# Attention pass of a four-layer graph network: gate products on ScalarE, landing waits on TensorE, product and row sum in one VectorE operation

## The chip, the cores and the metric

The kernel runs on one core of a Trainium2 chip. The metric is the device time of one execution in microseconds (us); less is better. The times of the kernel before are 6523.26, 6523.32 and 6528.59 us, median 6523.32.

## The reference

Four graph layers run one after the other over 6250 nodes of 128 features and 106250 edges that are sorted by destination. The change touches the first alone, a gated attention:

```python
q = x[dst] @ Wq.T
k = x[src] @ Wk.T
v = x[src] @ Wv.T
logits = jnp.sum(q * k, axis=-1, keepdims=True) / np.sqrt(D)
msg = jax.nn.sigmoid(logits) * v
agg = jax.ops.segment_sum(msg, dst, num_segments=N)
```

An output projection, a residual and layer norms follow. The other layers are a softmax attention, a GIN layer and two relational layers.

## The kernel before

**Items.** Edges are cut into tiles of 128 (831 of them), nodes into 49 blocks of 128. An item is one tile against one block; a tile that crosses a block boundary makes two items, so there are 880. Four items are a unit, and there are 220 units. The query table `own` holds x·(WqᵀWk)/√D for every node, and Wv and Wo are folded into a later product, so an edge needs only its gathered source row.

**What one unit costs in the attention pass.** VectorE writes the one-hot membership of the four items (`member`, line 752, bf16). TensorE turns it (L841), ScalarE copies the turned form out of PSUM (L789), and TensorE multiplies it with the blocks' query rows (`queries`, L849), which gives a query row for each edge. VectorE multiplies that with the gathered source rows, four operations (`products`, L813), and sums each row with one reduction over all four items (`logits`, L820). ScalarE takes the sigmoid (L794). VectorE multiplies the membership with the gate (`gates`, L825). TensorE multiplies gated membership and gathered rows (`sums`, L858), and VectorE adds the four results to the blocks' accumulators (`add_sums`, L878), each add behind the one before it.

**Order on each engine.** Every engine has a software pipeline written out by hand over steps n, and everything in a step is in program order. VectorE: first add of unit n-4, member of n, second add, products of n-2, third add, logits of n-2, fourth add, gates of n-2. TensorE: turn of n, queries of n-1, sums of n-3. ScalarE: copy of n-2, sigmoid of n-3. The steady part is a hardware loop over four steps.

**Numbers from memory.** Which block an item belongs to, which of the 64 ring slots holds its tile, and how many tile units must have landed are rows of a table. The sequencer of an engine loads them into registers: block numbers at L699, slots at L734, the landing count at L741, which is followed by a comparison of the loaded value with its bounds and then by a wait on the semaphore `landed`. In this pass VectorE's products wait for the landing; in the later sum passes (`sum_items`) TensorE does, with the same helper.

**Gathers.** GpSimd issues one indirect DMA of 128 rows for each tile (L719) into a ring of 64 tiles. From the 17th tile unit on, unit v is gathered once the sums of v-3 units are done (L715). SP turns the landings into the semaphore `landed` (L729).

Of the kernel before, what the change touches and what calls it, by code (L numbers as in the profile page):

```python
# [4 lines left out]
P = 128  # L5
# [3 lines left out]
ALU = mybir.AluOpType  # L9
ACT = mybir.ActivationFunctionType  # L10
AX = mybir.AxisListType

D = 128
# [9 lines left out]
UNIT = 4  # L23
RING = 4
# [28 lines left out]
def after(eng, sem, u, back=0, per=1, upto=None):  # L53

    value = u.at(per, (upto if upto is not None else per) - back * per)
    if isinstance(value, int) and value <= 0:
        return
    eng.wait_ge(sem, value)  # L58


def pipeline(eng, total, per, longest, step, peel=2):


    full = total // per
    for n in range(peel * per):
        step(Step(n // per, n % per, per))
    with eng.Fori(peel, full) as i:
        for s in range(per):
            step(Step(i, s, per))
    for n in range(full * per, total + longest):  # L70
        step(Step(n // per, n % per, per))


def stages(total, *parts):

    def step(u):
        for lag, stage in parts:
            v = u.back(lag)
            if v.exists(total):
                stage(v)  # L80
    return step
# [615 lines left out]
def block_numbers(nc, engine, K, g, u, units=1):  # L697

    return nc.values_load_multi_w_load_instructions(  # L699
        K.numbers[BLOCK_NO:BLOCK_NO + 1, bass.ds(u.at(UNIT), units * UNIT)], engines=(engine,), min_val=0, max_val=g.blocks - 1,  # L700
        skip_runtime_bounds_check_because="items are numbered within the blocks")[1]
# [22 lines left out]
def tell_landed(sp, g, gathered, landed):  # L724

    slots = TILE_RING // UNIT
    for v in range(g.tile_units):
        sp.wait_ge(gathered[v % slots], (v // slots + 1) * 16 * UNIT)
        sp.sem_inc(landed, 1)  # L729


def tile_slots(nc, engine, K, u):

    return nc.values_load_multi_w_load_instructions(  # L734
        K.numbers[SLOT_NO:SLOT_NO + 1, bass.ds(u.at(UNIT), UNIT)], engines=(engine,), min_val=0, max_val=TILE_RING - 1,
        skip_runtime_bounds_check_because="tiles are numbered within the ring")[1]


def after_landed(eng, K, g, landed, u):

    units = eng.value_load(K.numbers[LANDED:LANDED + 1, bass.ds(u.at(UNIT, UNIT - 1), 1)], min_val=1, max_val=g.tile_units)  # L741
    eng.wait_ge(landed, units)


def at_slot(K, slot, n):
    return K.ring[:, bass.ds(slot, 1), 0:n].rearrange("p a d -> p (a d)")
# [9 lines left out]
def attention_items(nc, g, K, x_table):  # L756

    with ExitStack() as ctx:
        M = Memory(nc, ctx, K, "attn")
        gathered = [M.sem(f"gathered{s}") for s in range(TILE_RING // UNIT)]  # L760
        landed, member_ready, turned, turned_out = (M.sem(n) for n in ("landed", "member", "turned", "turned_out"))
        query_ready, product_ready, logit_ready, gate_ready = (M.sem(n) for n in ("query", "product", "logit", "gate"))
        gated_ready, summed, added, cleared = (M.sem(n) for n in ("gated", "summed", "added", "cleared"))
        member_b = M.sb("member_b", [P, RING, UNIT, P], BF16)
        member_t = M.sb("member_t", [P, 2, UNIT, P])
        product = M.sb("product", [P, UNIT, P])
        logit, gate = M.sb("logit", [P, 2, UNIT]), M.sb("gate", [P, 2, UNIT])
        gated = M.sb("gated", [P, 2, UNIT, P])
        view = lambda bank: bank[:, :].rearrange("p (k d) -> p k d", k=UNIT)
        turned_view = lambda u: K.bank[u.s % 2][:, :].bitcast(BF16)[:, 0:UNIT * P].rearrange("p (k d) -> p k d", k=UNIT)  # L770
        bank_q, bank_s = K.bank[2:4], K.bank[4:6]
        N = g.units
        opened = M.sem("opened")
        block = ctx.enter_context(nc.Block())

        @block.gpsimd
        def _(pool):
            gather_tiles(nc, pool, K, g, x_table, K.src_tile, gathered, summed, opened)

        @block.sync  # L780
        def _(sp):
            tell_landed(sp, g, gathered, landed)

        @block.scalar
        def _(act):
            def copy_turned(u):
                after(act, turned, u)
                after(act, query_ready, u, 2)
                nc.scalar.copy(member_t[:, u.s % 2, :, :], turned_view(u)).then_inc(turned_out, 1)  # L789

            def sigmoid(u):
                after(act, logit_ready, u)
                after(act, gated_ready, u, 2)
                nc.scalar.activation(gate[:, u.s % 2, :], logit[:, u.s % 2, :], ACT.Sigmoid).then_inc(gate_ready, 1)  # L794

            pipeline(act, N, RING, 3, stages(N, (2, copy_turned), (3, sigmoid)))

        @block.vector
        def _(dve):
            nc.vector.memset(K.acc[:, :, :], 0.0).then_inc(cleared, 1)  # L800

            def members(u):
                after(dve, turned, u, RING)
                after(dve, gated_ready, u, RING)
                member(nc, K, u, member_b[:, u.s, :, :]).then_inc(member_ready, 1)

            def products(u):
                slot = tile_slots(nc, mybir.EngineType.DVE, K, u)
                after_landed(dve, K, g, landed, u)
                after(dve, query_ready, u)  # L810
                after(dve, logit_ready, u, 1)
                for k in range(UNIT):
                    last = nc.vector.tensor_tensor(product[:, k, :], bank_q[u.s % 2][:, k * P:(k + 1) * P],  # L813
                                                   at_slot(K, slot[k], D), ALU.mult)
                last.then_inc(product_ready, 1)

            def logits(u):
                after(dve, product_ready, u)
                after(dve, gate_ready, u, 2)
                nc.vector.tensor_reduce(logit[:, u.s % 2, :], product[:, :, :], AX.X, ALU.add).then_inc(logit_ready, 1)  # L820

            def gates(u):
                after(dve, gate_ready, u)
                after(dve, summed, u, 2)
                nc.vector.tensor_tensor(gated[:, u.s % 2, :, :], member_b[:, u.s, :, :],  # L825
                                        gate[:, u.s % 2, :].unsqueeze(2).broadcast_to([P, UNIT, P]),
                                        ALU.mult).then_inc(gated_ready, 1)

            dve.wait_ge(cleared, 1)

            add = add_sums(nc, dve, K, g, summed, added, bank_s)
            pipeline(dve, N, RING, 4, stages(N, (4, add(0)), (0, members), (4, add(1)), (2, products), (4, add(2)),
                                             (2, logits), (4, add(3)), (2, gates)))

        @block.tensor
        def _(pe):
            def turn(u):
                after(pe, member_ready, u)
                after(pe, turned_out, u, 2)
                for k in range(UNIT):  # L840
                    last = nc.tensor.transpose(turned_view(u)[:, k, :], member_b[:, u.s, k, :], K.ident_b[:, :])  # L841
                last.then_inc(turned, 1)

            def queries(u):
                b = block_numbers(nc, mybir.EngineType.PE, K, g, u)
                after(pe, turned_out, u)
                after(pe, product_ready, u, 2)
                for k in range(UNIT):
                    last = nc.tensor.matmul(bank_q[u.s % 2][:, k * P:(k + 1) * P], member_t[:, u.s % 2, k, :],  # L849
                                            at_block(K.own, b[k], D), start=True, stop=True)  # L850
                last.then_inc(query_ready, 1)

            def sums(u):
                slot = tile_slots(nc, mybir.EngineType.PE, K, u)
                after(pe, gated_ready, u)
                after(pe, added, u, 2, per=UNIT)
                for k in range(UNIT):
                    last = nc.tensor.matmul(bank_s[u.s % 2][:, k * P:(k + 1) * P], gated[:, u.s % 2, k, :],  # L858
                                            at_slot(K, slot[k], D), start=True, stop=True)
                last.then_inc(summed, 1)  # L860

            pipeline(pe, N, RING, 3, stages(N, (0, turn), (1, queries), (3, sums)))
# [954 lines left out]
```

## Time and profile before

| | |
|---|---|
| median of the runs | 6523.32 us |
| profiled execution | 6525.71 us |
| its span in the trace | 6523.8 us |
| mean granted clock of TensorE, share of full speed | 0.60 |
| TensorE busy | 50% |
| VectorE busy | 52% |
| ScalarE busy | 16% |
| GpSimd busy | 65% |

The attention pass lies between 122 and 1325 us of the span. Busy time counts an engine's own work; register loads, waits and branches of its sequencer are not counted, and appear as idle time before the next operation, under "issue" or under the semaphore that came last. Engine names with a q are sequencers. TensorE has two names, PE for products and PEld for weight loads.

### The profile page before, as it was taken

To read this page: it belongs to the slowest core of one execution; us is meant where nothing else is said; L and a number is where in the kernel's file an instruction comes from. 1 tells how busy PE (TensorE), PEld (TensorE's weight loads), DVE (VectorE), ACT (ScalarE), POOL (GpSimd) and SP (SyncE) were. 2 spreads that over 40 slices of the span, in tenths; PEclk is the share of its full clock that TensorE was granted. 3 is DMA by queue.
4 is the path that set the end of the run, shared out by engine and by line. 5 is a ranking of instruction groups with operands and counts; after the bars stand their busy time and mean duration, and the time that the engine had idled before them with its cause. 6 is when DMAs were issued, how large, how long until landed. Compare 5 with 4: busy or idle time off the path is not lost. (4 is left out here: it accounts for less than half of the span.)

```text
span 6523.8 us, 96974 instructions
## 1 busy us (share of the span) xinstructions
PE 3252.5 (50%) x16357; PEld 2655.8 (41%) x16358; DVE 3384.0 (52%) x10614; ACT 1022.8 (16%) x4116; POOL 4258.7 (65%) x4707
## 2 busy tenths in 40 slices
PE   4666666694444444403444446744444484444441
PEld 4555555543444444402333334433333343333331
DVE  5666666665666666674333335733333343333334
ACT  1111111133444444410000001400000020000000
POOL 3777777436766666536777775477777707777773
PEclk9777777755666656655555556855555585555555
DMA  2111111101211111111111112311111141111111
GB/s 56 49 48 48 48 48 48 31 17 45 56 50 49 50 49 49 40 34 47 52 53 52 53 53 67 135 53 53 52 53 53 52 162 54 53 53 52 53 53 41
DMA packets 210936, 352.96 MB, mean 54 GB/s; under 512 B 99057, under 2 KB 130820, under 8 KB 210692
## 3 DMA queue, kind: packets, MB, share of 16 engines
q0 software_dynamic: 134656, 279.65, 15.4%
q1 hardware_dynamic: 72332, 69.45, 3.1%
q10 hardware_dynamic: 3704, 1.63, 0.1%
q14 instruction: 216, 1.77, 0.1%
q8 instruction: 28, 0.46, 0.0%
HBM read 289.23 MB, written 61.20 MB: 54 GB/s over the span
## 5 line engine op out<-in xcount | busy, mean ns | idle before, releaser
L922 PE MATMUL bank<-ring,member 128*128 x5280 | 1355.2, 438 | 1977.0 <-SPq L729 1402.3
L878 DVE TENSOR_TENSOR acc<-acc,bank 128x128 f32 x3520 | 1005.0, 286 | 2036.2 <-PE bank L922 1617.0
L922 PEld LDWEIGHTS bank<-ring,member 128*128 128x128 f32 x5280 | 1166.1, 325 | 2165.7 <-issue 2165.7
L719 POOL DMA_INDIRECT ring<-rel_table,rel_tile x1664 | 1571.5, 944 | 667.3 <-issue 503.1
L1012 POOL DMA_INDIRECT ring<-soft_table,row_numbers x880 | 852.3, 969 | 391.0 <-issue 265.6
L719 POOL DMA_INDIRECT ring<-in_x,src_tile x832 | 844.4, 1015 | 290.5 <-issue 266.6
L719 POOL DMA_INDIRECT ring<-gin_table,src_tile x832 | 786.4, 945 | 258.3 <-issue 251.4
L1140 PE MATMUL bank<-ring,member 128*128 128x132 f32 x1760 | 426.4, 417 | 613.2 <-ACT member L1078 477.0
L1140 PEld LDWEIGHTS bank<-ring,member 128*128 128x128 f32 x1760 | 375.3, 311 | 633.6 <-issue 535.2
L752 DVE TENSOR_TENSOR member<-col,node 128x512 f32<-128x512 f32 x660 | 455.0, 690 | 39.7 <-issue 39.5
L849 PE MATMUL bank<-own,attn_member_t 128*128 x1760 | 364.8, 372 | 59.6 <-issue 53.8
L858 PE MATMUL bank<-ring,attn_gated 128*128 x1760 | 350.4, 365 | 7.0 <-DVE attn_gated L825 5.8
L849 PEld LDWEIGHTS bank<-own,attn_member_t 128*128 128x128 f32 x1760 | 310.0, 265 | 104.4 <-issue 104.4
L858 PEld LDWEIGHTS bank<-ring,attn_gated 128*128 128x128 f32 x1760 | 327.7, 278 | 19.7 <-issue 13.0
L813 DVE TENSOR_TENSOR attn_product<-bank,ring 128x128 f32<-128x128 f32 x880 | 194.6, 283 | 233.3 <-SPq L729 179.1
L1267 DVE TENSOR_TENSOR acc<-acc,bank 128x132 f32 x880 | 255.6, 290 | 106.9 <-issue 5.2
L841 PE MATMUL bank<-ident_b,attn_member_b 128*128 128x128 bf16 x880 | 104.0, 252 | 354.5 <-DVE attn_member_b L752 354.5
L1532 POOL TENSOR_TENSOR ring<-ring,affine 128x128 f32<-128x128 f32 x147 | 66.7, 453 | 282.4 <-DVE ring L1483 238.4
L841 PEld LDWEIGHTS bank<-ident_b,attn_member_b 128*128 128x128 bf16 x880 | 58.5, 109 | 404.4 <-DVE attn_member_b L752 273.9
L794 ACT ACTIVATE attn_gate<-attn_logit 128x4 f32<-128x4 f32 x220 | 45.2, 205 | 1021.3 <-DVE attn_logit L820 1021.3
L1368 ACT ACTIVATE rel_nodes_root<-rel_nodes_moments,eps 128x1 f32<-128x1 f32 x49 | 14.4, 295 | 1124.7 <-DVE rel_nodes_moments L1363 1124.7
L1603 ACT COPY rel_nodes_x_t<-bank 128x128 f32<-128x128 f32 x49 | 13.0, 265 | 1109.9 <-PE bank L1654 1109.9
(264 smaller groups left out, 4371.0 us busy)
## 6 DMA issues: line engine op xcount, KB each, us to landing
ring<-rel_table,rel_tile POOLq DMA_INDIRECT x1664, 2.5
rel_table<-gin_nodes_rows SPq DMA_DIRECT2D x49, 512.0 KB, 2.6
rel_table<-rel_nodes_rows SPq DMA_DIRECT2D x49, 512.0 KB, 2.6
ring<-soft_table,row_numbers POOLq DMA_INDIRECT x880
ring<-in_x,src_tile POOLq DMA_INDIRECT x832, 2.5
ring<-gin_table,src_tile POOLq DMA_INDIRECT x832, 2.5
soft_table<-attn_nodes_rows SPq DMA_DIRECT2D x49, 68.0 KB, 1.6
ring<-soft_table SPq DMA_DIRECT2D x49, 64.0 KB, 2.0
```

What stands on the lines that cost most here:

```text
L719: pool.indirect_dma_start(out=K.ring[:, at % TILE_RING, 0:D], out_offset=None, in_=table, in_offset=bass.IndirectOffsetOnAxis(ap=index[:, ...
L752: return nc.vector.tensor_tensor(K.member[:, u.s % RING, :, :] if out is None else out, bcast(K.col[:, :], 1, UNIT), K.node[:, bass.ds(u.a ...
L813: last = nc.vector.tensor_tensor(product[:, k, :], bank_q[u.s % 2][:, k * P:(k + 1) * P], at_slot(K, slot[k], D), ALU.mult)
L841: last = nc.tensor.transpose(turned_view(u)[:, k, :], member_b[:, u.s, k, :], K.ident_b[:, :])
L849: last = nc.tensor.matmul(bank_q[u.s % 2][:, k * P:(k + 1) * P], member_t[:, u.s % 2, k, :], at_block(K.own, b[k], D), start=True, stop=True)
L858: last = nc.tensor.matmul(bank_s[u.s % 2][:, k * P:(k + 1) * P], gated[:, u.s % 2, k, :], at_slot(K, slot[k], D), start=True, stop=True)
L878: nc.vector.tensor_tensor(into, into, banks[u.s % 2][:, k * P:(k + 1) * P], ALU.add).then_inc(added, 1)
L922: last = nc.tensor.matmul(banks[u.s % 2][:, k * P:(k + 1) * P], K.member[:, u.s, k, :], at_slot(K, slot[k], D), start=True, stop=True)
L1012: pool.indirect_dma_start(out=K.ring[:, u.s * CHUNK + k, 0:ROW1], out_offset=None, in_=table, in_offset=bass.IndirectOffsetOnAxis(ap=index ...
L1140: last = nc.tensor.matmul(sum_of(j, k), K.member[:, j, k, :], K.ring[:, u.s * CHUNK + j * UNIT + k, 0:W], start=True, stop=True)
L1267: nc.vector.tensor_tensor(into, into, sum_of(j, k), ALU.add).then_inc(added, 1)
L1532: nc.gpsimd.tensor_tensor(o, norm[:, u.s, :], affine[1][:, :], ALU.add).then_inc(j, 1)
```

## The change

The gate products move from VectorE to ScalarE as four operations with a per-partition scale, behind the sigmoid of the same unit. The landing count and its wait move from VectorE's products to TensorE's queries, which are one unit ahead. Product and row sum of an item become one VectorE operation with a sum output, so the reduction goes, and the product tile gets a second buffer.

```diff
@@ ScalarE
+            def gates(u):
+                after(act, gate_ready, u)
+                after(act, summed, u, 2)
+                for k in range(UNIT):
+                    last = nc.scalar.mul(gated[:, u.s % 2, k, :], member_b[:, u.s, k, :], gate[:, u.s % 2, k:k + 1])
+                last.then_inc(gated_ready, 1)
+
-            pipeline(act, N, RING, 3, stages(N, (2, copy_turned), (3, sigmoid)))
+            pipeline(act, N, RING, 3, stages(N, (2, copy_turned), (3, sigmoid), (3, gates)))
@@ VectorE
             def products(u):
                 slot = tile_slots(nc, mybir.EngineType.DVE, K, u)
-                after_landed(dve, K, g, landed, u)
                 after(dve, query_ready, u)
-                after(dve, logit_ready, u, 1)
+                after(dve, gate_ready, u, 2)
                 for k in range(UNIT):
-                    last = nc.vector.tensor_tensor(product[:, k, :], bank_q[u.s % 2][:, k * P:(k + 1) * P],
-                                                   at_slot(K, slot[k], D), ALU.mult)
-                last.then_inc(product_ready, 1)
-
-            def logits(u):
-                after(dve, product_ready, u)
-                after(dve, gate_ready, u, 2)
-                nc.vector.tensor_reduce(logit[:, u.s % 2, :], product[:, :, :], AX.X, ALU.add).then_inc(logit_ready, 1)
-
-            def gates(u):
-                after(dve, gate_ready, u)
-                after(dve, summed, u, 2)
-                nc.vector.tensor_tensor(gated[:, u.s % 2, :, :], member_b[:, u.s, :, :],
-                                        gate[:, u.s % 2, :].unsqueeze(2).broadcast_to([P, UNIT, P]),
-                                        ALU.mult).then_inc(gated_ready, 1)
+                    last = nc.vector.scalar_tensor_tensor(product[:, u.s % 2, k, :], bank_q[u.s % 2][:, k * P:(k + 1) * P], 1.0,
+                                                          at_slot(K, slot[k], D), ALU.mult, ALU.mult,
+                                                          accum_out=logit[:, u.s % 2, k:k + 1])
+                last.then_inc(logit_ready, 1)
@@
             pipeline(dve, N, RING, 4, stages(N, (4, add(0)), (0, members), (4, add(1)), (2, products), (4, add(2)),
-                                             (2, logits), (4, add(3)), (2, gates)))
+                                             (4, add(3))))
@@ TensorE
             def queries(u):
                 b = block_numbers(nc, mybir.EngineType.PE, K, g, u)
+                after_landed(pe, K, g, landed, u)
                 after(pe, turned_out, u)
-                after(pe, product_ready, u, 2)
+                after(pe, logit_ready, u, 2)
```

## Rows read from the trace of the kernel before

**Rows 1.** Page of the profile: busy time of each engine, share of the span, count.

```profile
PE 3252.5 (50%) x16357; PEld 2655.8 (41%) x16358; DVE 3384.0 (52%) x10614; ACT 1022.8 (16%) x4116; POOL 4258.7 (65%) x4707
```

**Rows 2.** Membership tile of the attention pass: ns min/median/max, first and last start.

```profile
L752 DVE TENSOR_TENSOR attn_member_b<-col,node x220: 683/692/694, 122.0 to 1306.1; 128x512 bf16<-128x512 f32 x110
```

**Rows 3.** Line 752 in stretches with and almost without gathers: busy (count), clock.

```profile
1100.00:1200.00 100.00, 12.47 (x18) 0.78 0.17 48
1200.00:1300.00 100.00, 12.46 (x18) 0.69 0.09 23
```

**Rows 4.** Timeline of one step and more: start, us, engine, line, idle before.

```profile
605.98 0.69 DVE L752 TENSOR_TENSOR attn_member_b<-col,node 128x512 bf16<-128x512 f32 x1
...
606.73 0.40 PE L841 MATMUL bank<-ident_b,attn_member_b 128*128 128x128 bf16 x4 [1.11 <-DVE attn_member_b L752]
...
607.46 1.15 PE L849 MATMUL bank<-own,attn_member_t 128*128 x8 [0.34 <-issue]
...
607.92 0.88 DVE L813 TENSOR_TENSOR attn_product<-bank,ring 128x128 f32<-128x128 f32 x4 [1.06 <-SPq L729]
...
608.54 1.77 PE L858 MATMUL bank<-ring,attn_gated 128*128 x8
...
611.25 0.29 DVE L878 TENSOR_TENSOR acc<-acc,bank 128x128 f32 x1 [0.69 <-issue]
611.55 0.69 DVE L752 TENSOR_TENSOR attn_member_b<-col,node 128x512 bf16<-128x512 f32 x1
```

**Rows 5.** Timeline of TensorE alone in the next step, at half clock.

```profile
613.40 2.07 PE L849 MATMUL bank<-own,attn_member_t 128*128 x8 [0.23 <-issue]
615.26 1.49 PE L858 MATMUL bank<-ring,attn_gated 128*128 x6
```

**Rows 6.** Who waited for whom, 120 to 1322 us: total us, times, longest.

```profile
PE bank L841 <- DVE attn_member_b L752: 354.5, 218, 8.7
DVE attn_product L813 <- SPq L729: 179.1, 169, 1.1
POOL ring L719 <- PE bank L858: 23.9, 28, 1.0
```

**Rows 7.** Register loads in the attention pass, lines 699 and 741: ns min/median/max.

```profile
L699 PEldq TENSOR_LOAD <-numbers x220: 327/332/352, 123.3 to 1309.3; - x110
L741 DVEq TENSOR_LOAD <-numbers x220: 531/532/540, 122.4 to 1316.8; - x110
```

**Rows 8.** One landing count on TensorE's sequencer in the GIN pass (L741), and the matmuls around it.

```profile
L741 PEldq FUSED_REGOPS  x2: 46/98/151, 3993.8 to 3994.4; - x2
L741 PEldq TENSOR_LOAD <-numbers x1: 481/481/481, 3993.9 to 3993.9; - x1
L741 PEldq SEQ_ASSERT  x1: 23/23/23, 3994.7 to 3994.7; - x1
3992.72 2.07 PE L922 MATMUL bank<-ring,member 128*128 x8 [2.98 <-SPq L729]
...
3995.03 1.22 PE L922 MATMUL bank<-ring,member 128*128 x4 [0.23 <-issue]
```

**Rows 9.** Busy time and granted clock (after POOL) in the attention and the GIN pass.

```profile
124.00:1324.00 1200.00, 786.33 (x4392) 679.44 (x4392) 816.72 (x2416) 164.50 (x440) 838.17 (x826) 0.74 0.16 45
3000.00:4000.00 1000.00, 435.94 (x1697) 375.12 (x1696) 377.89 (x1061) 0.00 (x0) 755.90 (x802) 0.51 0.18 53
```

**Rows 10.** Gathers: the page's group (us, mean ns); the line's ns min/median/max, first, last start.

```profile
L719 POOL DMA_INDIRECT ring<-in_x,src_tile x832 | 844.4, 1015 | 290.5 <-issue 266.6
...
L719 POOL DMA_INDIRECT ring<-in_x,src_tile x832: 938/945/1454, 116.0 to 1245.3; - x167
```

**Rows 11.** Prices nearest to the new operations, by line: ns min/median/max.

```profile
L1436 DVE SCALAR_TENSOR_TENSOR rel_nodes_z_in<-ring,rel_b x49: 279/284/288, 5248.3 to 5371.4; 128x128 f32<-128x128 f32 x49
L820 DVE TENSOR_REDUCE attn_logit<-attn_product x220: 674/679/686, 127.3 to 1318.9; 128x4 f32<-128x512 f32 x110
L1575 ACT ACTIVATE gin_nodes_hidden<-bank,gin_b x49: 367/389/392, 4022.6 to 4178.3; 128x128 f32<-128x128 f32 x49
```

More of the change, by code:

```diff
@@ L761, in attention_items @@
         landed, member_ready, turned, turned_out = (M.sem(n) for n in ("landed", "member", "turned", "turned_out"))
-        query_ready, product_ready, logit_ready, gate_ready = (M.sem(n) for n in ("query", "product", "logit", "gate"))
+        query_ready, logit_ready, gate_ready = (M.sem(n) for n in ("query", "logit", "gate"))
         gated_ready, summed, added, cleared = (M.sem(n) for n in ("gated", "summed", "added", "cleared"))
@@ L765, in attention_items @@
         member_t = M.sb("member_t", [P, 2, UNIT, P])
-        product = M.sb("product", [P, UNIT, P])
+        product = M.sb("product", [P, 2, UNIT, P])
         logit, gate = M.sb("logit", [P, 2, UNIT]), M.sb("gate", [P, 2, UNIT])
```

## The prediction

> **What bounds the kernel now.** I read the page first. No engine is busy for more than 65% of the span [rows 1], so a share of busy time decides nothing, and the pass that is changed has to be read by itself. Its memberships start from 122.0 to 1306.1 us, 220 of them [rows 2]: (1306.1 - 122.0) / 219 = 5.41 us for a unit. That step, times 220, is all that the change can move; the passes behind it start later or earlier and stay what they are.
>
> Who sets 5.41? GpSimd looks like it, with gathers issued without a break. But while gathers run, 18 memberships start in 100 us, and in the next 100 us, where the last gather starts at 1245.3 [rows 10], there are 18 again [rows 3]. GpSimd does not pace the units. The timeline of one step [rows 4] shows two closed chains instead.
>
> The first is **VectorE's own order**: it is idle for 1.06 us ahead of the products and for 0.69 us ahead of the first add, both times with its operands long ready, while its sequencer loads numbers into registers (a landing count takes 0.53 us for the load alone [rows 7]).
>
> The second goes **round by TensorE**: member of n, turn of n, queries of n-1, sums of n-3, then the first add of unit n-3, which on VectorE stands ahead of member of n+1. So all of TensorE's step lies between two memberships, and nothing of it can overlap the next. Its length: TensorE is idle for 1.11 us between its sums and its next turn where the sums were the last to come (release, add, member 0.69); 0.73 from turn to queries; 1.08 from queries to sums at full clock; and 1.15 for a group of eight at full clock, as the queries show [rows 4]. That is 4.07 us. At half clock the queries start 1.86 us ahead of the sums, and a group takes 2.07 [rows 5]: 1.11 + 0.73 + 1.86 + 2.07 = 5.77 us. The mean clock is 0.74 [rows 9], so about half of the steps are of each kind: 4.9. The waits say the same: TensorE waited 354.5 us in 218 times for a membership [rows 6], 1.63 us each, 0.52 more than the 1.11 it needs, and 5.41 - 0.52 = 4.89. VectorE's chain bounds most steps, TensorE's is half a microsecond behind it, and above it in steps at half clock.
>
> **The change, part by part.**
>
> *VectorE loses* the landing count with its wait (at least the 0.53 us load [rows 7]), the reduction, 0.68 [rows 11], and the gate product, 0.69 as the membership of the same size (its row is not shown apart). *It gains* the sum output. No operation of this kernel has one. Without it the operation costs 0.284 us [rows 11], as a product does; four take 0.88 in a row [rows 4]. The lower bound is nothing on top. For the upper bound I give each sum a whole second operation of the same length: 4 x 0.57 = 2.27. The third and fourth add now stand next to each other, for which I allow 0.3. VectorE's chain becomes 5.41 - 0.53 - 0.68 - 0.69 + 0.3 = 3.81, or 5.20 with the dear sums. I take the middle, 4.5. Neither end matters if TensorE's chain is longer than 5.20.
>
> *ScalarE gains* four products. The nearest row is an activation with a per-partition operand, 0.39 us [rows 11]: 1.56 a unit beside a copy and a sigmoid that take under 0.8 together; it is busy for 164.5 of 1200 us [rows 9]. The gates of unit n-3 are made once its logits are there, a whole step ahead of the sums that read them. I put them at nothing; their cover is that step, and they would show only from about 5 us a unit.
>
> *The products' second buffer and the new semaphore counts* cost nothing: they only allow more.
>
> *TensorE gains the landing count.* It stands in the queries, between turn and queries, and that is on the second chain. In the GIN pass TensorE does this same load: the first register operation starts at 3993.8, the load takes 0.48, then a second register operation of 0.15 and the comparison at 3994.7 [rows 8]. From first to last that is 0.9 to 1.0 us; I take 0.95. What could hide it? The sequencer cannot begin before the turn has been let go, as it waits there for the membership, and the turn itself is short: queries follow 0.34 us behind its end already, for the block numbers alone (load 0.33 [rows 7]). So nothing covers it, and I add all of it. Bounds: in the GIN pass two groups that wait for nothing, with two loads between them, start 3995.03 - 3992.72 = 2.31 apart [rows 8], against 1.86 with one load in this pass at the same clock [rows 5]. That is 0.45 more, but behind eight matmuls that cover a part; it is the lower end. The upper end is 1.1, if the block load beside it slows from 0.33 to the 0.48 seen there.
>
> Its wait itself costs nothing, I think: GpSimd takes (844.4 + 290.5 - 23.9) / 208 = 5.34 us for four gathers when it waits for nobody [rows 6, 10], less than the new step, so landings run ahead. Behind this wait stand the sums of n-3 and, through them, VectorE.
>
> **The sum.** TensorE's chain becomes 4.07 + 0.95 = 5.02 at full and 5.77 + 0.95 = 6.72 at half clock. It is now above VectorE's 4.5 in every step, so it is the step. Longer idle stretches of TensorE should lower its clock: it is 0.74 here and 0.51 in the GIN pass, where TensorE stands idle for longer [rows 9]. I let it fall to 0.72, my choice, near this pass since the work in a step is the same. Then 56% of the steps are at half clock: 0.44 x 5.02 + 0.56 x 6.72 = 5.97. The change: (5.97 - 5.41) x 220 = +123 us. The profiled execution took 6525.7, 2.4 above the median; 6525.7 + 123 - 2.4 = 6646 us.
>
> **The rivals.**
>
> *Main case, chance 0.79.* As above. With 0.8 for the count and the clock kept: 5.75, +75 us, 6598. With 1.1 and a clock of 0.65: 0.3 x 5.17 + 0.7 x 6.87 = 6.36, +209, 6732.
>
> *Faster: the count is hidden on TensorE, 0.08.* Its price there is then zero, TensorE's chain stays at 4.89, VectorE's falls below it, and the step is 4.9: -0.52 x 220 = -114 us, 6409. It needs a sequencer that runs ahead of a wait. Against it stands the 0.34 us that the block numbers already show behind each turn [rows 4]. It decides the sign at 0.52 us: a count that costs more than that makes the kernel slower.
>
> *Half hidden, 0.05.* At 0.45 the step is 5.34 to 5.45, within 13 us of before. Differences within 0.2% (13 us) are about what a measurement of this kernel can't tell from none.
>
> *GpSimd paces after all, 0.02, faster.* Gathers take 1.015 us in the mean and 0.945 in the median, up to 1.454 [rows 10]: some are longer, which could be those that start within a membership or a gate product. One of the two goes away: 832 x 0.07 / 2 = 29 us less, 6494. Rows 3 speak against it. The Trainium skill (SBUF — State Buffer, "SBUF: two separate sides") states that a VectorE operation with two SBUF inputs holds the port pair it shares with GpSimd against a GpSimd operation that reads SBUF, and by that rule the longer gathers are just this; the trace agrees with the longer gathers, not with a gain from them.
>
> *The clock falls to its lower level, 0.06, slower still.* If the longer gap keeps it near 0.5 as in the GIN pass [rows 9], nearly each step takes 6.72: +1.31 x 220 = +288 us, 6812. The work of a step is twice that of the GIN pass, which speaks against it. The Trainium skill (TensorE: Matmul & The Clock Gate, "Part 1: The HAM clock gate") says that the throttled clock is the default and recent activity releases it, so that a chain with more idle time in it pays twice; the two clocks above agree in direction.
>
> *ScalarE or the sum output as the bound* would take 5 us a unit of gate products, or over 0.7 us for each sum; I see no row for either.
>
> **How the numbers follow.** Slower by over 0.2%: 0.79 + 0.06 = 0.85. Within: 0.05. Faster: 0.08 + 0.02 = 0.10. The main case alone spans 6590 to 6740. The range of eight in ten takes in what lies below it towards the half-hidden case and a part of the clock case: 6540 to 6770.
>
> **What would show it.** Right: TensorE idles some 1.3 us ahead of the queries instead of 0.34, memberships start about 6 us apart, TensorE's wait for a membership drops to 1.1 us in each step, and VectorE's first add waits for the sums for over 1 us nearly every time; GpSimd waits for the sums far more often than 28 times. The idle time ahead of the products shrinks below 0.3 us. Wrong: an idle time ahead of the queries below 0.8 us, or a first add that waits for nothing.

## The result and the profile after

The changed kernel takes 6761.28 us (median of four runs, 6759.45 to 6762.77) against 6525.78 for the kernel before on the same chip. The ratio is 1.0359, 95% interval 1.0343 to 1.0375: 235 us slower. The forecast was +123 us, so the sign held and the size was half of what came. The time lies inside the stated range, 9 us below its upper end, and outside what the main case alone allowed (up to 6740).

The memberships of the attention pass, by tile, answer to [rows 2]:

```profile
L752 DVE TENSOR_TENSOR attn_member_b<-col,node x220: 683/692/717, 121.3 to 1547.4; 128x512 bf16<-128x512 f32 x110
```

(1547.4 - 121.3) / 219 = 6.51 us for a unit, where it was 5.41. The difference times 220 is 242 us, so the whole loss is in this pass. The pass in one window (span, then busy time and count of PE, PEld, DVE, ACT, POOL, then granted clock, DMA share, GB/s) answers to [rows 9]:

```profile
124.00:1546.00 1422.00, 920.57 (x4335) 804.16 (x4336) 558.77 (x2812) 424.56 (x1303) 812.60 (x826) 0.56 0.13 38
```

Two things moved at once. VectorE went from 817 to 559 us of work, as intended. TensorE, with the same matmuls to do, went from 786 to 921 us busy, because its clock fell from 0.74 to 0.56. The waits of the pass from 120 to 1560 us (total, times, longest) answer to [rows 6]:

```profile
DVE acc L874 <- PE bank L854: 815.4, 217, 5.8
POOL ring L719 <- PE bank L854: 336.5, 191, 18.0
...
PE bank L836 <- DVE attn_member_b L752: 264.4, 217, 8.7
PE bank L845 <- DVE attn_product L819: 243.7, 215, 1.6
```

VectorE's first add now waits for the sums in nearly each unit, and GpSimd waits 191 times where it waited 28 times. TensorE waits only 264.4 / 217 = 1.2 us for a membership, which is what the way round costs. It now stands still ahead of its queries as well, and the view puts that down to VectorE's products. Whether this name is right is the first question for the experiments. The timeline of one step (start, us, engine, line, idle before) answers to [rows 4]:

```profile
699.48 0.69 DVE L752 TENSOR_TENSOR attn_member_b<-col,node 128x512 bf16<-128x512 f32 x1
...
700.23 0.61 PE L836 MATMUL bank<-ident_b,attn_member_b 128*128 128x128 bf16 x4 [1.18 <-DVE attn_member_b L752]
...
700.67 0.08 DVE L819 DVE_READ_ACCUMULATOR attn_product<-bank,ring 128x1 f32 x1
700.67 0.28 DVE L819 SCALAR_TENSOR_TENSOR attn_product<-bank,ring 128x128 f32<-128x128 f32 x1
...
701.30 0.08 DVE L819 DVE_READ_ACCUMULATOR attn_product<-bank,ring 128x1 f32 x1
...
701.65 1.28 ACT L800 ACTIVATE attn_gated<-attn_member_b,attn_gate 128x128 f32<-128x128 bf16 x4
...
701.90 2.07 PE L845 MATMUL bank<-own,attn_member_t 128*128 x8 [1.07 <-DVE attn_product L819]
...
703.76 1.91 PE L854 MATMUL bank<-ring,attn_gated 128*128 x8
...
705.82 0.29 DVE L874 TENSOR_TENSOR acc<-acc,bank 128x128 f32 x1 [3.81 <-PE bank L854]
706.04 0.69 DVE L752 TENSOR_TENSOR attn_member_b<-col,node 128x512 bf16<-128x512 f32 x1
706.79 0.61 PE L836 MATMUL bank<-ident_b,attn_member_b 128*128 128x128 bf16 x4 [1.11 <-DVE attn_member_b L752]
```

The reader is to see a single closed ring: membership, turn, a pause, queries, sums, first add, membership. From turn to queries it is 701.90 - 700.23 = 1.67 us, which was 0.73. The last sum output of unit n-2 is done at 701.38, half a microsecond ahead of the queries that are said to wait for it. What TensorE's sequencer does there stands under line 741 (ns min/median/max; the later passes are in the count too):

```profile
L741 PEldq FUSED_REGOPS  x1728: 46/151/165, 123.6 to 6657.9; - x192
L741 PEldq TENSOR_LOAD <-numbers x880: 477/481/497, 123.0 to 6657.4; - x176
L741 PEldq SEQ_ASSERT  x880: 22/23/26, 123.8 to 6658.1; - x176
```

### The profile page after: what moved, and what is told of

Its sections match the earlier page's. It is cut to its first block and busy times, and to the rows that moved or that the text cites. A ratio compares the mean times of both kernels' runs of the same rounds, so it can differ in the third digit from the quotient of the medians.

```text
span 6757.6 us, 98129 instructions
## 1 busy us (share of the span) xinstructions
PE 3392.9 (50%) x16357; PEld 2786.9 (41%) x16358; DVE 3135.7 (46%) x11054; ACT 1292.9 (19%) x4996; POOL 4231.6 (63%) x4707
## 5 line engine op out<-in xcount | busy, mean ns | idle before, releaser
L719 POOL DMA_INDIRECT ring<-in_x,src_tile x832 | 819.5, 985 | 543.6 <-PE bank L854 336.5
L845 PE MATMUL bank<-own,attn_member_t 128*128 x1760 | 436.6, 426 | 248.5 <-DVE attn_product L819 243.7
L845 PEld LDWEIGHTS bank<-own,attn_member_t 128*128 128x128 f32 x1760 | 373.1, 313 | 301.2 <-issue 301.2
L854 PE MATMUL bank<-ring,attn_gated 128*128 x1760 | 415.6, 416 | 3.8 <-ACT attn_gated L800 1.9
L854 PEld LDWEIGHTS bank<-ring,attn_gated 128*128 128x128 f32 x1760 | 394.8, 328 | 7.9 <-issue 7.4
L800 ACT ACTIVATE attn_gated<-attn_member_b,attn_gate 128x128 f32<-128x128 bf16 x880 | 281.0, 390 | 7.1
L836 PE MATMUL bank<-ident_b,attn_member_b 128*128 128x128 bf16 x880 | 123.2, 288 | 264.4 <-DVE attn_member_b L752 264.4
L819 DVE SCALAR_TENSOR_TENSOR attn_product<-bank,ring 128x128 f32<-128x128 f32 x880 | 206.1, 287 | 22.8 <-PE bank L845 4.8
```

The costliest lines, as they stand in the source:

```text
L719: pool.indirect_dma_start(out=K.ring[:, at % TILE_RING, 0:D], out_offset=None, in_=table, in_offset=bass.IndirectOffsetOnAxis(ap=index[:, ...
L800: last = nc.scalar.mul(gated[:, u.s % 2, k, :], member_b[:, u.s, k, :], gate[:, u.s % 2, k:k + 1])
L819: last = nc.vector.scalar_tensor_tensor(product[:, u.s % 2, k, :], bank_q[u.s % 2][:, k * P:(k + 1) * P], 1.0, at_slot(K, slot[k], D), ALU ...
```

## The experiments

Four theories of the loss were open. **A**: the register load of the landing count, with its arithmetic and comparison, lies open between turn and queries. **B**: the queries wait for the products, as the view of waits says. **C**: the gate products, now on ScalarE, come late for the sums. **D**: the wait on `landed` itself holds TensorE, not the loads ahead of it. Each kernel computes all of the reference, and the ratio is to the kernel before.

**Landing back on VectorE** (from the changed kernel):

```diff
                 slot = tile_slots(nc, mybir.EngineType.DVE, K, u)
+                after_landed(dve, K, g, landed, u)
@@ queries
-                after_landed(pe, K, g, landed, u)
```

> The changed kernel with the landing count and its wait put back ahead of VectorE's products; gates on ScalarE and the sum output stay. Theory A (the count lies open between turn and queries, on the chain member, turn, queries, sums, first add): TensorE's chain is 4.9 us again at the clock of before, VectorE's own chain is shorter (about 4.4), so the step is 4.9 to 5.0 and the time about 6420 us (6390 to 6470), the idle time ahead of the queries 0.3 us. Theory B (the queries wait for VectorE's products, as the row of waits in the changed kernel names them): the place of the count does not matter, the time stays near 6760. Theory C (the gates on ScalarE come too late for the sums): also near 6760.

Measured: 6450.52 us, ratio 0.9883 [0.9867, 0.9900]. Its queries in the timeline, with B's and C's waits all in place:

```profile
701.29 1.15 PE L845 MATMUL bank<-own,attn_member_t 128*128 x8 [0.34 <-issue]
```

The pause is back to the 0.34 us of before, though the products write the same buffers and ScalarE makes the gates. B and C fall. The rest of the change is a gain of 1.2%.

**Landing alone moved** (from the kernel before, the other two parts left out):

```diff
@@ products
-                after_landed(dve, K, g, landed, u)
@@ queries
+                after_landed(pe, K, g, landed, u)
```

> The kernel before with nothing changed but the landing count, which moves from VectorE's products to TensorE's queries. Theory A: the whole loss is here, a step of 6.4 to 6.5 us and 6740 to 6765 us, since VectorE's chain (4.9 or less without the count) stays below TensorE's. Theories B and C: 6525 or less, as VectorE has less to do and neither gates nor products changed.

Measured: 6774.59 us, ratio 1.0378 [1.0361, 1.0395], 10 us above what A gave; the memberships start from 120.9 to 1547.6 us, 6.51 apart, and the window of this pass again has the clock at 0.56. This one edit is the whole loss. The other two parts, added to it, take away 13 us (6761.28); the intervals of the two ratios overlap, so this may also be nothing. Here the products and the gates are those of the kernel before, which speaks against B and C once more.

**The count loaded twice** (from the changed kernel):

```diff
                 b = block_numbers(nc, mybir.EngineType.PE, K, g, u)
+                pe.value_load(K.numbers[LANDED:LANDED + 1, ...], min_val=1, max_val=g.tile_units)
                 after_landed(pe, K, g, landed, u)
```

> The changed kernel with the landing count loaded a second time on TensorE ahead of the queries, with its comparison, without a second wait. Theory A: each step grows by the whole of one count less the wait's own instruction, 0.8 to 1.0 us, so 6940 to 6980 us if the clock stays where it is. Theory B or C: the second load lies under the wait for VectorE or ScalarE, and the time stays within 20 us of 6761.

Measured: 6899.27 us, ratio 1.0569 [1.0552, 1.0587]. That is 138 us more than the changed kernel and 41 under the expected range: a miss. The mean time from turn to queries grew by 0.65 us and not by 0.95, since the load that now comes second takes 0.31 us in place of 0.48 and has no address arithmetic ahead of it. The pass in one window, and the wait ahead of the queries:

```profile
124.00:1680.00 1556.00, 897.46 (x4340) 795.81 (x4340) 559.71 (x2815) 424.48 (x1303) 812.59 (x825) 0.64 0.13 35
```

```profile
PE bank L846 <- issue: 395.2, 214, 2.2
```

0.65 x 220 = 143 us explains the time. In 214 of its steps the view of waits now names no semaphore for the same, longer pause, so the name it gave in the changed kernel was only the event that came last beside the loads. The clock came out against the expectation: TensorE idles longer and its granted clock over the pass is 0.64, not 0.56 or less. The mean hides where the full clock was granted. Two stretches of one step, the pause ahead of the queries and then queries and sums (columns as above):

```profile
704.00:705.90 1.90, 0.00 (x0) 0.00 (x0) 1.24 (x10) 1.08 (x4) 1.30 (x2) 0.93 0.13 35
705.91:709.20 3.29, 3.29 (x16) 3.29 (x16) 0.00 (x0) 0.86 (x3) 1.89 (x2) 0.53 0.22 60
```

The clock is 0.93 while TensorE stands still and 0.53 while it works. The same holds over the pass: a matmul of the queries or of the sums takes 421 ns in the median in both kernels, and only one of the turn is faster, 229 ns where it was 311. So the higher mean bought almost nothing. Why the full clock falls on the pause stays open.

**The numbers first** (from the changed kernel; loads and landing wait stay on TensorE but stand ahead of the turn, where its sequencer waits for the membership anyway):

```diff
+            blocks = {}
...
-            def queries(u):
-                b = block_numbers(nc, mybir.EngineType.PE, K, g, u)
+            def numbers(u):
+                blocks[0] = block_numbers(nc, mybir.EngineType.PE, K, g, u)
                 after_landed(pe, K, g, landed, u)
+
+            def queries(u):
+                b = blocks[0]
...
-            pipeline(pe, N, RING, 3, stages(N, (0, turn), (1, queries), (3, sums)))
+            pipeline(pe, N, RING, 3, stages(N, (1, numbers), (0, turn), (1, queries), (3, sums)))
```

> The changed kernel with TensorE's block numbers, landing count and landing wait of the queries moved ahead of the turn in the same step, so that they run while TensorE waits for the membership anyway; the order of matmuls stays. Theory A (the count costs because it lies open between turn and queries): the queries start 0.4 to 0.6 us behind the turn instead of 1.7, TensorE's chain is 3.8 at full and 5.7 at half clock, and the step 4.7 to 5.1 us: 6390 to 6450 us. Rival D (it is the earlier wait for the landing itself that costs, not the loads): about 6760 or more, as the wait is earlier still.

Measured: 6400.41 us, ratio 0.9804 [0.9788, 0.9821]. TensorE in its timeline:

```profile
704.00 0.39 PE L838 MATMUL bank<-ident_b,attn_member_b 128*128 128x128 bf16 x4 [1.27 <-DVE attn_member_b L752]
...
704.37 1.15 PE L850 MATMUL bank<-own,attn_member_t 128*128 x8
```

The queries stand right behind the turn. The same loads and the same wait, on the same engine, now add nothing between turn and queries, so D falls, and A is shown: the place of the loads (the landing count's, and here the block numbers' too) makes a difference of 6761.28 - 6400.41 = 361 us, clock included.

**Sums ahead of the queries** (from the changed kernel; the sums of n-3 run while the sequencer loads for the queries):

```diff
-            pipeline(pe, N, RING, 3, stages(N, (0, turn), (1, queries), (3, sums)))
+            pipeline(pe, N, RING, 3, stages(N, (0, turn), (3, sums), (1, queries)))
```

> The changed kernel with TensorE's order turn, sums, queries in place of turn, queries, sums. Theory A: the queries and the count leave the chain that closes over VectorE's add and membership (it is about 3.1 us at full and 4.2 at half clock then), so the next bound decides: TensorE's own order, about 3.9 to 5.2 us a step, or GpSimd's gathers at 5.0 to 5.1 us for four. I expect 6400 to 6440 us, faster than both kernels. Theory B: the queries still wait for the products, about 6760. Theory C: the sums stand nearer behind the gates than before, so it is slower than 6761.

Measured: 6398.37 us, ratio 0.9800 [0.9783, 0.9816]. The gathers by tile, and who waits in the pass from 120 to 1200 us:

```profile
L719 POOL DMA_INDIRECT ring<-in_x,src_tile x832: 940/944/1458, 115.2 to 1184.8; - x167
```

```profile
PE bank L845 <- SPq L729: 273.1, 170, 3.6
POOL ring L719 <- issue: 245.3, 805, 0.3
```

In the changed kernel the last gather started at 1472.9 us. Here GpSimd issues from end to end with 0.3 us between two gathers, and TensorE waits for landings 170 times: a third bound, (1184.8 - 115.2) / 831 x 4 = 5.15 us for four gathers, has come up. As 832 gathers serve 220 units, that is 4.87 us for a unit; the memberships are (1178.7 - 121.2) / 219 = 4.83 apart. Gathers without a break are not enough to show this bound. With the landing back on VectorE they run without one too, from 115.9 to 1180.2 us, but the memberships there go on to 1232.3, 5.07 apart. A run meant to hold both repairs (the numbers behind the sums) came to the very same order of instructions as this one. Its edit and its text:

```diff
-            pipeline(pe, N, RING, 3, stages(N, (0, turn), (3, sums), (1, queries)))
+            pipeline(pe, N, RING, 3, stages(N, (0, turn), (3, sums), (1, numbers), (1, queries)))
```

> The changed kernel with both repairs: TensorE's order turn, sums, queries, and the queries' numbers loaded in one place ahead of them, between the sums and the queries. Theory: with either repair alone the gathers on GpSimd set the pass (832 of them from 115 to 1182 or 1185 us without a break, 5.1 us for four), so both together give nothing more: 6390 to 6405 us. If TensorE's or VectorE's order still set the step in one of the two, it is below 6385.

6396.02 us, 0.9800 [0.9784, 0.9817]: a repeat of the run above and no answer on the two together. That took another kernel, with the numbers at the start of the step and no wait there:

```diff
+            blocks = {}
...
+            def numbers(u):
+                blocks[0] = block_numbers(nc, mybir.EngineType.PE, K, g, u)
+                blocks[1] = pe.value_load(K.numbers[LANDED:LANDED + 1, ...], min_val=1, max_val=g.tile_units)
@@ queries
-                b = block_numbers(nc, mybir.EngineType.PE, K, g, u)
-                after_landed(pe, K, g, landed, u)
+                b = blocks[0]
+                pe.wait_ge(landed, blocks[1])
...
+            pipeline(pe, N, RING, 3, stages(N, (1, numbers), (0, turn), (3, sums), (1, queries)))
```

> The changed kernel with both repairs really in place: the block numbers and the landing count are loaded at the start of TensorE's step, ahead of the turn, and the order is turn, sums, queries, with the wait for the landing at the queries. Theory A (the register loads between turn and queries are the whole loss, and once they are out of the way GpSimd's gathers set the pass): the loads are then hidden like in the run with the numbers first, the gathers go from 115 to about 1183 us without a break as in the two runs before, and the time is 6385 to 6405 us. Rival (in those two runs TensorE's or VectorE's order still set part of the steps, and the gathers only looked continuous): the two repairs add up, the gathers end before 1165 us, and the time is below 6385 us. If the loads ahead of the turn were now open themselves, since no queries stand behind the turn to cover them: 6420 us or more, with TensorE idle about 1 us ahead of each turn beyond its wait for the membership.

Measured: 6392.09 us, ratio 0.9791 [0.9774, 0.9807], in the lowest place of all, though its interval overlaps the others'. The gathers run without a break here too, from 115.7 to 1177.4 us, and the last membership starts at 1172.5. The two repairs don't add up; GpSimd sets this pass once either is in.

**How much is the clock?** Two matmuls of 512 columns are added to each turn of the changed kernel; nothing reads their result.

```diff
                 for k in range(UNIT):
+                    if k == UNIT - 1:
+                        for j in range(2):
+                            nc.tensor.matmul(K.bank[6 + j][:, :], K.ident_b[:, :], member_b[:, u.s, :, :], start=True, stop=True)
                     last = nc.tensor.transpose(...)
```

> The changed kernel with two extra matmuls of 512 columns (bf16, into two banks that nobody reads) between the third and fourth transpose of each turn, so that TensorE works while its sequencer loads the numbers. They need two more dispatches, and at full clock about 0.4 us, at half 0.9 us of TensorE. Theory clock (beyond the count itself, a half of the loss is the granted clock's fall from 0.74 to 0.56, which TensorE's idle time brings about): the clock rises to 0.65 or above and the time is 6640 to 6740 us. Against it: the clock stays near 0.56, the step grows by 0.1 to 0.4 us, and the time is 6785 to 6850.

Measured: 6631.30 us, ratio 1.0161 [1.0144, 1.0178], below the expected range, and 130 us less than the changed kernel for more work.

```profile
124.00:1424.00 1300.00, 888.89 (x4833) 684.83 (x4830) 566.36 (x2853) 430.65 (x1321) 812.66 (x826) 0.76 0.17 42
```

The time from turn to queries is the same as in the changed kernel (1.70 us in the mean of both), but the clock is 0.76 and the memberships are (1410.4 - 121.6) / 219 = 5.88 us apart. So at about the clock of before the landing count costs 5.88 - 5.41 = 0.47 us a unit, +104 us, net of what VectorE's chain had already taken, and the fall of the clock another 0.63 us, some 130.

**The other parts alone** (each from the kernel before). Gate products on ScalarE:

```diff
@@ VectorE: its gates(u) and their place in the pipeline go
@@ ScalarE
+            def gates(u):
+                ...
+                    last = nc.scalar.mul(gated[:, u.s % 2, k, :], member_b[:, u.s, k, :], gate[:, u.s % 2, k:k + 1])
```

> The kernel before with only the gate products on ScalarE. Theory A (before, VectorE's own chain sets the step, TensorE's is 0.4 to 0.5 us below it): VectorE loses 0.7 us of 5.41, TensorE's chain of 4.9 to 5.0 becomes the bound, and the time is 6430 to 6460 us. If ScalarE's products come late instead, 6525 or more.

Measured: 6449.74 us, 0.9881 [0.9865, 0.9897]. And the product with a sum output, without the reduction:

```diff
@@ VectorE: logits(u) and its place in the pipeline go
+                    last = nc.vector.scalar_tensor_tensor(product[...], bank_q[...], 1.0, at_slot(K, slot[k], D),
+                                                          ALU.mult, ALU.mult, accum_out=logit[:, u.s % 2, k:k + 1])
```

> The kernel before with only product and row sum in one VectorE operation. Theory A: VectorE loses the reduction (0.6 us from start to start) and pays 0.01 us an item for the sum, as the changed kernel's rows show (0.21 from product to product); TensorE's chain is the next bound: 6430 to 6470 us. If VectorE's gain is smaller, since its register loads are what sets its chain, 6480 to 6525.

Measured: 6462.66 us, 0.9900 [0.9883, 0.9916]. Each is a gain of about 1%, and together (the first experiment) they give no more than the one: once VectorE is out of the way, TensorE is next (in the first experiment VectorE's first add waits for the sums 215 times).

**The order alone, in the kernel before** (sums ahead of queries, the line shown above):

> The kernel before with only TensorE's order changed to turn, sums, queries. If VectorE's own chain set most steps before (5.41, TensorE's 0.5 below it), taking TensorE's chain away brings only the steps at half clock: 6500 to 6525 us. If TensorE's chain had set the step before, it would be 6440 or less.

Measured: 6471.67 us, ratio 0.9915 [0.9899, 0.9932], between the two cases expected: a miss that corrects the reading of the kernel before. Its memberships are 5.14 us apart. VectorE's first add, in three steps of the kernel before and then in two of this one:

```profile
605.76 0.29 DVE L878 TENSOR_TENSOR acc<-acc,bank 128x128 f32 x1 [0.70 <-PE bank L858]
...
611.25 0.29 DVE L878 TENSOR_TENSOR acc<-acc,bank 128x128 f32 x1 [0.69 <-issue]
...
617.32 0.29 DVE L878 TENSOR_TENSOR acc<-acc,bank 128x128 f32 x1 [1.16 <-PE bank L858]
```

```profile
707.63 0.29 DVE L878 TENSOR_TENSOR acc<-acc,bank 128x128 f32 x1 [0.21 <-issue]
...
713.11 0.29 DVE L878 TENSOR_TENSOR acc<-acc,bank 128x128 f32 x1 [0.68 <-issue]
```

Nothing of VectorE's was touched. In the kernel before the first add waited for the sums in most steps, as the view of waits from 120 to 1322 us says; with the new order no such line is left:

```profile
DVE acc L878 <- PE bank L858: 99.1, 140, 1.2
```

The step that rows 4 show is another kind. Its 0.69 us under "issue" stand in every fourth step, where the hardware loop branches back ahead of the load of the block numbers, and they are still there with the new order, 0.68. That idle time is VectorE's own. Sorted by TensorE's clock (steps with all their matmuls in the trace; a step is full if over 95% of its 16 matmuls took under 400 ns, half if under 25% did, mixed else), the mean distances between memberships are:

```
kernel                    full clock     half clock     mixed
before                    5.24 (x58)     5.70 (x77)     5.35 (x56)
order alone               5.17 (x63)     5.20 (x49)     5.26 (x59)
landing back on VectorE   4.41 (x48)     5.48 (x49)     5.30 (x94)
changed                   none           6.62 (x162)    6.28 (x29)
changed with the filler   5.34 (x71)     6.61 (x54)     6.05 (x66)
```

So in the kernel before VectorE mostly set the steps at full clock, at 5.1 to 5.2, and TensorE those at half clock, at 5.7.

## Why the prediction was right in sign and short in size

- **Which pass, and what sets it.** Right: the loss is all in the steps of this pass, and GpSimd did not pace the kernel before.
- **The path and the price of the count.** Right. The count was put at 0.95 us in the open. Measured from turn to queries in the mean: 0.744 us before and 1.695 after, 0.951 more. The experiment without it and the one with it alone stand on both sides of zero, at -1.2% and +3.8%.
- **The chain at either clock.** Forecast 5.02 and 6.72. At half clock 6.62 was measured, close. Steps at full clock there were none in the changed kernel; with the filler, which left the time from turn to queries as it was, they took 5.34. The first experiment, where VectorE waits for TensorE in nearly each step and the count is not on TensorE, has 4.41 at full clock for the forecast's 4.07. So the chain at full clock was taken about 0.3 us too short; which of its terms it was stays open.
- **The clock: this is the term that was mis-sized.** I chose 0.72, with 56% of the steps at half clock. It was 0.56. By the forecast's own two figures 88% at half clock gives 0.12 x 5.02 + 0.88 x 6.72 = 6.52, and 6.51 was measured. So close a match is partly luck, as no step was at full clock: 162 were at half, with 6.62, and 29 mixed, with 6.28. The argument "the work in a step is the same" failed: the work was, but it stood in a longer step with a second pause in it. The bounds of the main case stopped at a clock of 0.65, and the rival with the lower level was given 0.06 at 0.5; what came lies between them. The Trainium skill (TensorE: Matmul & The Clock Gate, "Part 1: The HAM clock gate") calls the throttled level the default, which activity releases. The filler run agrees (0.56 to 0.76 with more work in the same pause); the double load, with more idle time and 0.64, does not, though its full clock fell on the pauses and the turn.
- **VectorE's own chain at 5.41.** Partly wrong, as the run with the order alone shows: it needs about 5.1, and waits for TensorE's sums, above all in half-clock steps (5.70 on average), made up the rest. The register loads that the prediction saw ahead of the first add are real in the one step it read, the fourth of the loop, and in most others the first add waited for the sums. The forecast was not touched, as TensorE's chain decided after the change. The rival with a hidden count put the step at 4.9 and 6409 us. By the prediction's own 5.34 us for four gathers GpSimd would have stood above that, 5.34 x 208 / 220 = 5.05 for a unit. With the loads really hidden the time is 6400, set by the gathers at about 4.8, so that 6409 came close by luck.
- **The sum output.** Bounded by 0 and 0.284 us a piece, middle taken. It is near nothing: products follow each other 0.21 us apart in the timeline, where they were (0.88 - 0.28) / 3 = 0.20 apart [rows 4].
- **ScalarE.** Right: the four products take 1.28 us, beside work of other engines, and no wait for them is left.
- **The gathers.** Their mean fell from 1015 to 985 ns, 832 x 0.03 = 25 us of GpSimd's time, near what that rival expected, but off the path: GpSimd was waiting for the sums. That the gate product's going did it is not shown. With the landing alone moved, and VectorE's operations as before, the mean is 1081; with the gate product kept and the reduction gone it is 978.
- **What was to be seen.** All of it came: 1.07 us idle ahead of the queries (1.3 was named), memberships 6.5 apart (6 was named), TensorE's wait at 1.2, first adds waiting in 217 units, no idle time ahead of the products.

## What to carry to other kernels

In these runs the loads of an engine's sequencer lay open where the piece of work ahead of them waits for a semaphore and is short (0.95 us of loads behind a turn of 0.4 to 0.6). The same loads cost nothing that shows ahead of that wait, or where TensorE's order takes them out of the ring, as far as the gathers, which set the pass then, let it be seen. Before a wait is moved to an engine, look whether that engine's whole step lies in the ring that sets the pace, and work out the chain at either clock: a pause put into it is paid once in time and, here, once more in clock. When a view names a semaphore for an idle time, take the register loads away first; move the loads and leave the wait. And read an idle time in several steps of the loop before it is put into a sum: the one that is shown can be the exception.

## What the runs showed of the hardware beyond that

- TensorE's granted clock in this pass was 0.74 to 0.82 in all kernels with a step of 4.8 to 5.4 us that were read for it, 0.56 at 6.51, 0.64 at 7.11, and 0.76 at 5.88 with filler work. It does not simply follow the idle time, and at 0.64 the matmuls of queries and sums were no faster than at 0.56 (421 ns in the median of both); why stays open.
- A VectorE operation with a sum output has a second record beside each, here of the changed kernel by line (ns min/median/max):

```profile
L819 DVE DVE_READ_ACCUMULATOR attn_product<-bank,ring x880: 81/83/85, 126.5 to 1558.4; 128x1 f32 x176
```

The Trainium skill (VectorE: DVE Perf Modes, "Two Vector instructions with no wait between them") says that such an operation is two instructions, and the trace agrees. The 83 ns lie beside the next product, which starts at the same time (700.67 in the timeline).

- The same load of a landing count takes 0.53 us on VectorE's sequencer [rows 7] and 0.48 on TensorE's, and 0.31 on TensorE's when it repeats the address just loaded:

```profile
L741 PEldq TENSOR_LOAD <-numbers x880: 306/481/497, 123.8 to 6796.9; - x176
```

This row is of the kernel with the count loaded twice. The added load has a line of its own, with 0.48 us; the one behind it in the same step is among these of line 741, and its records are the shortest ones.
